# Four attention layers of a graph network: the first block in pieces, the second mixing ahead of the fourth block's scores

## The chip, the cores and the metric

The kernel runs on one core of a Trainium2 chip. The metric is the device time of one execution in microseconds; the time given is the median of the runs. A profiled execution of the same program gives the trace.

## The reference, cut to what matters

A graph of 3125 nodes with 256 features and 50000 edges passes through four networks with a layer norm between them. The second one is what this case is about: four layers, each of which does, with its own number `beta`:

```
h_norm = h * rsqrt(sum(h * h) + eps)
logits = beta * sum(h_norm[src] * h_norm[dst])        # one per edge
m      = segment_max(logits, dst)
ex     = exp(logits - m[dst])
alpha  = ex / (segment_sum(ex, dst)[dst] + eps)
h      = relu(segment_sum(alpha * h[src], dst))
```

So each destination node takes a softmax over its edges, and the mean of its sources' rows with these weights.

## The kernel before

The edges are counted into a dense 3200 x 3200 matrix in DRAM, and layer 0 replaces each count by its logarithm (a very negative number where there is no edge). A layer works through 25 blocks of 128 destination nodes; `w` is the block, `k` its buffer (two in turn; in layer 0 three for the logits). In the code layers are 0 to 3. For a block:

- SyncE loads its 128 x 3200 row block `L` of log counts (`load_counts`).
- TensorE makes the scores, block against all nodes, in eight chunks of 400 columns (`scores`, L1158): six matmuls of float16 high and low parts a chunk, each chunk into one of four PSUM banks. Chunk c may start when VectorE has done with chunk c - 4.
- VectorE adds `beta` times the scores to `L` (`logit`, L1360), takes the row's maximum (L1372) and its negative (L1373).
- ScalarE takes the exponential with the row sum (`exps`, L1228) and rounds it to float16, the high half (L1231). VectorE subtracts to get the low half in four parts (`low`, L1416). In layer 0 the exponential and the high half come in two halves.
- SyncE transposes each half in one DMA (`turn_high` L1093, `turn_low` L1098).
- TensorE mixes: 75 matmuls of the transposed halves with the node rows (`mix`, L1182). VectorE scales the result by the inverse of the row sum (`invert`) and stores it (`finish`, L1434).

Layers 1 to 3 also sum edge features for a later network, six tiles of edges a block. VectorE compares ids into an equality table `same` (`match`, L1380) and makes target rows (`places_part`), TensorE merges with it (`merge`, L1168), ScalarE copies the result (`totals`, L1243), and GpSimd scatters it to DRAM with six indirect DMAs (`scatter`, L1318).

All orders are written out by hand, one program per engine; semaphores join them, and an engine does its instructions strictly in order. The two first parts and the last ones are written out, those between run in a loop of pairs (`for_pairs`). `window_part(w, k)` of TensorE does scores of block w + 2, merge w + 1, mixing w. Part 0 is different: merges 0 and 1, mixing 0, then scores of block 2. VectorE's part w does logits of block w + 2 with the low halves of block w + 1 after its first four chunks, maximum, tables of block w + 2, inversion w + 1, finish w. Ahead of part 0 VectorE has logits of block 0, logits of block 1 with the low halves of block 0 after the sixth chunk, and tables 0 and 1. In part 0 the low halves of block 1 come before the logits of block 2.

Of the kernel before, what the change touches and what calls it, by code (L numbers as in the profile page):

```python
# [13 lines left out]
P = 128  # L14
# [96 lines left out]
class Program:  # L111
# [809 lines left out]
    def attention(self, layer, T, HS, betas, places, ss):  # L921
# [21 lines left out]
        max_ready, exp_ready, e_high, e_low = (self.sem(n + x) for x in ("max", "exp", "ehigh", "elow"))  # L943
        turned_in, merged = self.sem(n + "turned_in"), self.sem(n + "merged")
        carry_in = self.sem(n + "carry_in")
        mixed, done, chain = (self.sem(n + x) for x in ("mixed", "done", "chain"))
        with ExitStack() as ctx:
            L = self.sb(ctx, n + "L", [P, 2 if layer else 3, NPAD])
# [13 lines left out]
            mx, neg, den, rden = (self.sb(ctx, n + x, [P, 2]) for x in ("mx", "neg", "den", "rden"))  # L962
            shares, links = (1, 3) if layer else (2, 4)
            den_of = den.rearrange("p (k h) -> p k h", h=1) if layer else self.sb(ctx, n + "den_of", [P, 2, 2])
            table = self.io["counts"][0:CELLS, :].rearrange("(w p f) o -> w p (f o)", p=P, f=NPAD)
            carry = self.sb(ctx, n + "carry", [P, CARRY])
            norm, next_norm = self.sb(ctx, n + "norm", [P, W]), self.sb(ctx, n + "next_norm", [P, W])
# [56 lines left out]
            def half(h):  # L1024

                return slice(h * NPAD // shares, (h + 1) * NPAD // shares)
# [17 lines left out]
            @block.sync  # L1044
            def _(sp):
                def load_counts(w, k):
                    if layer == 0:
                        for h, done in enumerate((self.front_done, self.back_done)):
                            pairs = sp.value_load(self.need[0:1, h, at(w):at(w) + 1], min_val=64,
                                                  max_val=64 * LATE + 16)  # L1050
                            sp.wait_ge(done, pairs)
                            sp.sem_inc(sp_tick, 1)
                    wait_pos(sp, exp_ready, w - 1 if layer else shares * (w - 2))
                    sp.sem_inc(sp_tick, 1)
                    wait_pos(sp, count_in, 16 * w)
                    sp.sem_inc(sp_tick, 1)
                    sp.dma_start(L[:, buf(w, k), :], table[bass.ds(at(w), 1), :, :]
                                 .rearrange("w p f -> p (w f)"), max_dma_last_dim=PIECE).then_inc(count_in, 16)

                def store_logs(w, k):  # L1060

                    if layer == 0:
                        sp.wait_ge(masked, w + 1)
                        sp.sem_inc(sp_tick, 1)
                        wait_pos(sp, stored, 16 * w)
                        sp.sem_inc(sp_tick, 1)
                        sp.dma_start(table[bass.ds(at(w), 1), :, :].rearrange("w p f -> p (w f)"),
                                     L[:, buf(w, k), :], max_dma_last_dim=PIECE).then_inc(stored, 16)

                def load_edges(w, k):  # L1070
                    if layer == 0:
                        return
                    wait_pos(sp, merged, w - 1)
                    sp.sem_inc(sp_tick, 1)
                    wait_pos(sp, placing, 3 * (w - 1))
                    sp.sem_inc(sp_tick, 1)
                    wait_pos(sp, attr_in, 32 * w)
                    sp.sem_inc(sp_tick, 1)
                    e = group(w) * P
                    sp.dma_start(attr[:, k, :, 0:MUL], self.io["attr64"][bass.ds(e, TABLES * P), :]  # L1080
                                 .rearrange("(q p) c -> p q c", p=P)).then_inc(attr_in, 16)
                    sp.dma_start(ids[:, k, :], self.io["ids"][0:1, bass.ds(e, TABLES * P)]
                                 .to_broadcast([P, TABLES * P])).then_inc(attr_in, 16)

                def turn_high(w, k):

                    wait_pos(sp, turned_in, 32 * w)
                    sp.sem_inc(sp_tick, 1)
                    wait_pos(sp, mixed, w - 1)
                    sp.sem_inc(sp_tick, 1)  # L1090
                    sp.wait_ge(e_high, shares * (w + 1))
                    sp.sem_inc(sp_tick, 1)
                    sp.dma_start_transpose(PT[0][:, k, :, :], parts[0][:, k, :]).then_inc(turned_in, 16)  # L1093

                def turn_low(w, k):
                    sp.wait_ge(e_low, w + 1)
                    sp.sem_inc(sp_tick, 1)
                    sp.dma_start_transpose(PT[1][:, k, :, :], parts[1][:, k, :]).then_inc(turned_in, 16)  # L1098

                def window_part(w, k, ahead=True):  # L1100
                    if ahead:
                        load_counts(w + 3, 1 - k)
                    turn_high(w + 1, 1 - k)
                    if w + 2 < W if isinstance(w, int) else True:
                        load_edges(w + 2, k)
                    turn_low(w + 1, 1 - k)
                    if ahead:
                        store_logs(w + 3, 1 - k)

                load_counts(0, 0)  # L1110
                load_counts(1, 1)
                load_edges(0, 0)
                load_edges(1, 1)
                store_logs(0, 0)
                store_logs(1, 1)
                if layer == 0:
                    load_counts(2, 0)
                turn_high(0, 0)
                turn_low(0, 0)
                if layer:  # L1120
                    load_counts(2, 0)
                store_logs(2, 0)
                run(sp, window_part, W - 3)
                window_part(W - 3, 0, ahead=False)
                window_part(W - 2, 1, ahead=False)
                if layer == 0:
                    sp.wait_ge(stored, 16 * W)

            @block.tensor
            def _(pe):  # L1130
# [41 lines left out]
                def mix(w, k, turns=()):  # L1172
                    if isinstance(w, int) and w == 0:
                        pe.wait_ge(h_low, HALVES)
                    pe.wait_ge(turned_in, 32 * (w + 1))
                    wait_pos(pe, done, w - 1)
                    for t in range(W):
                        if t == W // 2:
                            for j in turns:
                                tail(j)  # L1180
                        for a, b in ((0, 0), (0, 1), (1, 0)):
                            last = nc.tensor.matmul(ps[:, 6 + k, 0:D], PT[a][:, k, t, :], HS[b][:, t, :],  # L1182
                                                    start=(t, a, b) == (0, 0, 0), stop=(t, a) == (W - 1, 1))
                    last.then_inc(mixed, 1)

                def window_part(w, k, ahead=True, turns=()):
                    first = isinstance(w, int) and w == 0
                    if ahead and not first:
                        scores(w + 2)
                    if layer and (w + 1 < W if isinstance(w, int) else True):  # L1190
                        if first:
                            merge(0, 0)
                        merge(w + 1, 1 - k)
                    mix(w, k, turns)
                    if first:
                        scores(2)

                pe.wait_ge(consts, 2 if layer else 1)
                if layer == 0:
# [14 lines left out]
            def _(act):  # L1214
# [8 lines left out]
                def exps(w, k):  # L1223
# [3 lines left out]
                    for h in range(shares):  # L1227
                        nc.scalar.activation(Ex[:, half(h)], L[:, buf(w, k), half(h)], ACT.Exp, bias=neg[:, k:k + 1],  # L1228
                                             accum_out=den_of[:, k, h:h + 1]).then_inc(exp_ready, 1)
                        act.wait_ge(exp_ready, shares * w + h + 1)  # L1230
                        nc.scalar.copy(parts[0][:, k, half(h)], Ex[:, half(h)]).then_inc(e_high, 1)  # L1231

                def logs(w, k):

# [44 lines left out]
                if layer == 0:  # L1279
                    logs(0, 0)  # L1280
                    logs(1, 1)
                exps(0, 0)
                logs_ahead(2, 0)
                exps(1, 1)
                run(act, window_part, W - 3)
# [53 lines left out]
            def _(dve):  # L1339
                def mask(w, k):  # L1340

                    if layer == 0:
                        dve.wait_ge(logged, w + 1)
                        row = L[:, buf(w, k), :]
                        nc.vector.scalar_tensor_tensor(row, row, -NO_EDGE, row, ALU.mult, ALU.min).then_inc(masked, 1)

                def logit(w, k, ahead=False, before=True, lows_after=None):
                    if layer == 0:
                        dve.wait_ge(masked, w + 1)
# [3 lines left out]
                    for c in range(NSC):  # L1353
                        if ahead and c == NSC - 2:
# [4 lines left out]
                        row = L[:, buf(w, k), cols]  # L1359
                        nc.vector.scalar_tensor_tensor(row, ps[:, c % 4, 0:SC], betas[:, layer:layer + 1], row,  # L1360
                                                       ALU.mult, ALU.add).then_inc(logits, 1)
                        if lows_after is not None:
                            if c == lows_after:
                                for part in range(LOWS):
                                    low(w - 1, 1 - k, part)
                        elif c < LOWS and before:
                            low(w - 1, 1 - k, c)
                    if isinstance(w, int) and w == W - 1 and spans:
                        next_sums()
                    dve.wait_ge(logits, NSC * (w + 1))  # L1370
                    t = Tally(chain, 0 if isinstance(w, int) and w == 0 else w * links + 1 - links)
                    t.link(dve, nc.vector.tensor_reduce(mx[:, k:k + 1], L[:, buf(w, k), :], AX.X, ALU.max))  # L1372
                    nc.vector.tensor_scalar(neg[:, k:k + 1], mx[:, k:k + 1], -1.0, None,  # L1373
                                            ALU.mult).then_inc(max_ready, 1)

# [127 lines left out]
                logit(1, 1, True, lows_after=5 if layer else None)  # L1503
                places_part(0, 0)
                places_part(1, 1)
                invert(0, 0)
                if layer == 0:
                    dve.wait_ge(self.kept, 16)
# [756 lines left out]
```

## Time and profile before

| | |
|---|---|
| median of three runs | 3858.47 us (3851.95 to 3865.24) |
| profiled execution | 3860.66 us, span 3858.9 us |
| TensorE matmul busy | 3269.4 us, 85% |
| VectorE busy | 2825.1 us, 73% |
| GpSimd busy | 2373.4 us, 62% |
| ScalarE busy | 1755.7 us, 45% |
| TensorE clock granted over the span | 0.938 of full |

Times in the trace are microseconds from the start of the span. Layer 1 begins at about 1613, layer 2 at 2092 and layer 3 at 2575. Matmuls overlap in the records, so that the start of the next one tells more than the end of one. Idle time in square brackets stands ahead of the instruction, with what ended it.

### The profile page before, as it was taken

The page shows a single profiled execution, that of the slowest core. Times are in us where ns is not written, and L with a number is a line of the kernel's source. Part 1 is how long each engine was busy: PE and PEld are TensorE (multiplying, and loading weights), DVE is VectorE, ACT ScalarE, POOL GpSimd, SP SyncE. Part 2 cuts the span into 40 slices and gives each one's busy share as a digit, 9 for nine tenths or more (in the row PEclk, how much of TensorE's full clock was granted, in tenths as well). Part 3 has the DMA queues.
Part 4 walks back from the last instruction along what each step waited for, and adds up shares of the span by engine and source line. Part 5 has one row for each costly group of instructions (what it writes and reads, how often), then busy time and mean ns, then how long its engine had stood idle before and what let it go on. Part 6 is the DMA issues. An engine that isn't in the chain of part 4 may idle for free. (4 is left out here: it accounts for less than half of the span.)

```text
span 3858.9 us, 69319 instructions
## 1 busy us (share of the span) xinstructions
PE 3269.4 (85%) x19240; PEld 2314.1 (60%) x19240; DVE 2825.1 (73%) x6133; ACT 1755.7 (45%) x3275; POOL 2373.4 (62%) x1790
## 2 busy tenths in 40 slices
PE   2898988987388776889998999988999797788877
PEld 1555555556255454667776677766777555566653
DVE  8677777754576675789897889878988565666664
ACT  1677777774455555533434343443333222222224
POOL 2577777776788885155655555555555525777770
PEclk9899999998699888989999999999999899999997
DMA  9833333343698997699997999979999815556551
GB/s 348 265 75 80 76 76 76 76 74 20 166 214 184 228 227 185 164 216 231 231 232 155 216 227 237 226 147 211 232 232 231 174 43 140 157 159 161 158 150 35
DMA packets 1200277, 649.66 MB, mean 168 GB/s; under 512 B 965330, under 2 KB 1160316, under 8 KB 1198524
## 3 DMA queue, kind: packets, MB, share of 16 engines
q1 hardware_dynamic: 1018188, 490.13, 52.6%
q0 software_dynamic: 164816, 130.66, 19.8%
q10 hardware_dynamic: 17056, 26.51, 2.0%
q8 instruction: 71, 1.16, 0.1%
q14 instruction: 146, 1.20, 0.1%
HBM read 371.18 MB, written 112.08 MB: 125 GB/s over the span
## 5 line engine op out<-in xcount | busy, mean ns | idle before, releaser
L1318 POOL DMA_INDIRECT sums<-l_total,l_place x450 | 746.3, 1658 | 616.8 <-issue 293.7
L1158 PE MATMUL ps<-Thi 128*128 128x400 f16 x1600 | 553.7, 346 | 191.1 <-DVE l_L L1360 177.1
L1182 PE MATMUL ps<-Hhi,l_PThi 128*128 128x256 f16 x2500 | 685.1, 274 | 10.6 <-DMA l_PTlo<-l_elo 10.6
L1182 PE MATMUL ps<-Hlo,l_PThi 128*128 128x256 f16 x2500 | 685.0, 274 | 0.0
L1182 PE MATMUL ps<-Hhi,l_PTlo 128*128 128x256 f16 x2500 | 684.8, 274 | 0.0
L535 PE MATMUL ps<-prod,oh 128*128 128x512 f32 x880 | 507.6, 660 | 80.9 <-ACT prod L480 59.2
L405 POOL DMA_INDIRECT rows<-in_x_blocks,rec x440 | 424.1, 964 | 229.0 <-issue 128.0
L300 POOL DMA_INDIRECT counts<-times,cell x280 | 503.5, 1798 | 92.7 <-issue 90.9
L1158 PE MATMUL ps<-Tlo,Thi 128*128 128x400 f16 x1600 | 552.4, 345 | 0.0
L1158 PE MATMUL ps<-Thi,Tlo 128*128 128x400 f16 x1600 | 551.0, 344 | 0.0
L1360 DVE SCALAR_TENSOR_TENSOR l_L<-ps,betas,l_L 128x400 f32<-128x400 f32 x800 | 478.4, 626 | 94.2 <-PE ps L1158 58.5
L1228 ACT ACTIVATE l_E<-l_L,l_neg 128x3200 f32<-128x3200 f32 (+1 forms) x125 | 303.6, 2429 | 471.4 <-DVE l_neg L1373 471.4
L1879 POOL DMA_INDIRECT h_rows<-rows,h_sd x440 | 416.5, 947 | 140.0 <-issue 114.3
L480 ACT ACTIVATE prod<-rows,ra 128x128 f32<-128x128 f32 x1320 | 427.8, 388 | 0.0
L1416 DVE TENSOR_TENSOR l_elo<-l_E,l_ehi 128x800 f16<-128x800 f32 x400 | 390.3, 982 | 30.8 <-ACT l_ehi L1231 30.6
L1158 PEld LDWEIGHTS ps<-Thi 128*128 (+1 forms) x1600 | 161.0, 101 | 341.9 <-DVE l_L L1360 181.9
L1372 DVE TENSOR_REDUCE l_mx<-l_L 128x1 f32<-128x3200 f32 x100 | 348.6, 3486 | 3.3
L1907 PE MATMUL ps<-h_msg,h_oh 128*128 128x256 f32 x880 | 254.8, 414 | 110.9 <-ACT h_msg L1920 107.6
L1920 ACT ACTIVATE h_msg<-h_pre 128x512 f32<-128x512 f32 x220 | 138.5, 630 | 422.7 <-DVE h_pre L1957 420.3
L537 PEld LDWEIGHTS ps<-prod,oh 128*128 128x128 f32 x880 | 177.9, 202 | 231.1 <-issue 231.1
L1231 ACT CAST l_ehi<-l_E 128x3200 f16<-128x3200 f32 (+1 forms) x125 | 290.7, 2325 | 3.9
L476 ACT ACTIVATE prod<-rows,ra 128x256 f32<-128x256 f32 x440 | 218.9, 498 | 126.6 <-DMA rows<-in_x_blocks,rec 94.1
(244 smaller groups left out, 5760.2 us busy)
## 6 DMA issues: line engine op xcount, KB each, us to landing
l_L<-counts SPq DMA_DIRECT2D x100, 1600.0 KB
counts<-l_L SPq DMA_DIRECT2D x25, 1600.0 KB, 6.8
l_ids<-in_ids SPq DMA_DIRECT2D x75, 384.0 KB
h_attr<-in_attr SPq DMA_DIRECT2D x220, 128.0 KB
counts<-zeros ACTq DMA_DIRECT2D x13, 1600.0 KB, 18.0
counts<-zeros SPq DMA_DIRECT2D x12, 1600.0 KB, 27.3
l_attr<-in_attr SPq DMA_DIRECT2D x75, 192.0 KB
sums<-l_total,l_place POOLq DMA_INDIRECT x450
```

The source lines that it names most:

```text
L300: pool.indirect_dma_start(out=self.io["counts"], out_offset=bass.IndirectOffsetOnAxis(ap=self.cell[:, t:t + 1], axis=0), in_=self.times[:, ...
L405: pool.indirect_dma_start(out=rows[:, k, q, :], out_offset=None, in_=io["x_blocks"], in_offset=bass.IndirectOffsetOnAxis(ap=rec[:, k, q, 0 ...
L480: last_op = nc.scalar.activation(prod[:, r, D + (m - 1) * P:D + m * P].rearrange("p (c i) -> p c i", c=2), both, ACT.Copy, scale=ra[:, b % ...
L535: nc.tensor.matmul(out[:, 0:512], oh[:, r, :], prod[:, r, 0:512], start=q == 0, stop=q == 1)
L1158: last = nc.tensor.matmul(ps[:, c % 4, 0:SC], T[a][:, t, q], T[b][:, t, cols], start=(t, a, b) == (0, 0, 0), stop=(t, a) == (1, 1))
L1182: last = nc.tensor.matmul(ps[:, 6 + k, 0:D], PT[a][:, k, t, :], HS[b][:, t, :], start=(t, a, b) == (0, 0, 0), stop=(t, a) == (W - 1, 1))
L1228: nc.scalar.activation(Ex[:, half(h)], L[:, buf(w, k), half(h)], ACT.Exp, bias=neg[:, k:k + 1], accum_out=den_of[:, k, h:h + 1]).then_inc( ...
L1318: pool.indirect_dma_start(out=self.io["sums"], out_offset=bass.IndirectOffsetOnAxis(ap=place[:, k, q:q + 1], axis=0), in_=total[:, k, q, : ...
L1360: nc.vector.scalar_tensor_tensor(row, ps[:, c % 4, 0:SC], betas[:, layer:layer + 1], row, ALU.mult, ALU.add).then_inc(logits, 1)
L1372: t.link(dve, nc.vector.tensor_reduce(mx[:, k:k + 1], L[:, buf(w, k), :], AX.X, ALU.max))
L1416: ins = nc.vector.tensor_tensor(parts[1][:, k, cols], Ex[:, cols], parts[0][:, k, cols], ALU.subtract)
L1879: pool.indirect_dma_start(out=rows[:, k, q, :], out_offset=None, in_=io["rows3"], in_offset=bass.IndirectOffsetOnAxis(ap=sd[:, k, q, 0:1], ...
```

## The change

In layers 1 to 3 only, and there for the first two blocks:

- Block 0's maximum is taken chunk by chunk (`part_max`), each one chunk behind the logits, and then over the eight results.
- Its exponential, high half and low half come in two pieces, of 13 and 12 tiles of 128 columns (1664 and 1536), with own semaphores. The two row sums are added ahead of `invert(0, 0)`. The four parts of the low half become two.
- SyncE issues four transposes for block 0 in place of two: high and low of the first piece, then high and low of the second. Mixing 0 waits for the second pair only ahead of its fourteenth tile.
- TensorE's part 1 does merge 2 and mixing 1 first, and then the scores of block 3, as part 0 did already with block 2.

```diff
+            front, rest = W // 2 + 1, slice((W // 2 + 1) * P, NPAD)
...
+                    for x, ready in ((0, first_high), (1, first_low)):
+                        sp.wait_ge(ready, 1)
+                        sp.dma_start_transpose(PT[x][:, 0, 0:front, :],
+                                               parts[x][:, 0, 0:front * P]).then_inc(first_in, 16)
+                    for x, ready in ((0, e_high), (1, e_low)):
+                        sp.wait_ge(ready, 1)
+                        sp.dma_start_transpose(PT[x][:, 0, front:W, :], parts[x][:, 0, rest]).then_inc(turned_in, 16)
...
+                    split = layer and isinstance(w, int) and w == 0
+                    if split:
+                        pe.wait_ge(first_in, 32)
+                    else:
+                        pe.wait_ge(turned_in, 32 * (w + 1))
                     wait_pos(pe, done, w - 1)
                     for t in range(W):
+                        if split and t == front:
+                            pe.wait_ge(turned_in, 32)
...
                     first = isinstance(w, int) and w == 0
-                    if ahead and not first:
+                    behind = isinstance(w, int) and w <= (1 if layer else 0)
+                    if ahead and not behind:
                         scores(w + 2)
...
                     mix(w, k, turns)
-                    if first:
-                        scores(2)
+                    if behind:
+                        scores(w + 2)
...
+                def first_exps():
+                    act.wait_ge(max_ready, 1)
+                    for h, cols, ready, high in ((0, slice(0, front * P), first_exp, first_high),
+                                                 (1, rest, exp_ready, e_high)):
+                        nc.scalar.activation(Ex[:, cols], L[:, 0, cols], ACT.Exp, bias=neg[:, 0:1],
+                                             accum_out=den_first[:, h:h + 1]).then_inc(ready, 1)
+                        act.wait_ge(ready, 1)
+                        nc.scalar.copy(parts[0][:, 0, cols], Ex[:, cols]).then_inc(high, 1)
...
+                def part_max(c):
+                    f = FIRST_CHUNKS[layer][c]
+                    nc.vector.tensor_reduce(mx_of[:, c:c + 1], L[:, 0, f * SC:(f + 1) * SC], AX.X,
+                                            ALU.max).then_inc(first_max, 1)
+                def first_lows():
+                    for cols, high, ready in ((slice(0, front * P), first_high, first_low), (rest, e_high, e_low)):
+                        dve.wait_ge(high, 1)
+                        nc.vector.tensor_tensor(parts[1][:, 0, cols], Ex[:, cols], parts[0][:, 0, cols],
+                                                ALU.subtract).then_inc(ready, 1)
...
+                        if layer and isinstance(w, int) and w == 0 and c:
+                            dve.wait_ge(logits, c)
+                            part_max(c - 1)
...
+                        part_max(NSC - 1)
+                        dve.wait_ge(first_max, NSC)
+                        t.link(dve, nc.vector.tensor_reduce(mx[:, 0:1], mx_of[:], AX.X, ALU.max))
```

## Rows read from the trace of the kernel before

**Rows 1.** Stretches of layer 1 (us): TensorE busy us, granted clock, DMA share, GB/s

```profile
1613.00:1713.00 100.00, 80.11 (x519) 0.86 0.90 201
1713.00:2041.00 328.00, 328.00 (x2510) 1.00 1.10 232
```

**Rows 2.** TensorE in order of time, layer 1: start, length, what, idle ahead

```profile
1645.82 2.82 PE L1168 MATMUL ps<-l_attr,l_same 128*128 128x65 f32 x12 [10.57 <-DVE l_same L1380]
1649.26 2.82 PE L1168 MATMUL ps<-l_attr,l_same 128*128 128x65 f32 x12 [0.63 <-DVE l_same L1380]
1651.88 0.42 PE L1182 MATMUL ps<-Hhi,l_PThi 128*128 128x256 f16 x1
...
1661.32 0.33 PE L1158 MATMUL ps<-Thi 128*128 128x400 f16 x1
...
1669.44 0.33 PE L1158 MATMUL ps<-Thi 128*128 128x400 f16 x1
...
1678.91 0.52 PE L1158 MATMUL ps<-Thi 128*128 128x400 f16 x1 [5.24 <-DVE l_L L1360]
...
1686.39 1.45 PE L1168 MATMUL ps<-l_attr,l_same 128*128 128x65 f32 x12
...
1695.86 0.33 PE L1158 MATMUL ps<-Thi 128*128 128x400 f16 x1
...
1713.45 0.33 PE L1158 MATMUL ps<-Thi 128*128 128x400 f16 x1
```

**Rows 3.** VectorE in order of time, layer 1

```profile
1621.09 3.57 DVE L1360 SCALAR_TENSOR_TENSOR l_L<-ps,betas,l_L 128x400 f32<-128x400 f32 x6 [0.80 <-DMA l_L<-counts]
1625.04 0.63 DVE L1360 SCALAR_TENSOR_TENSOR l_L<-ps,betas,l_L 128x400 f32<-128x400 f32 x1 [0.38 <-PE ps L1158]
...
1626.72 3.48 DVE L1372 TENSOR_REDUCE l_mx<-l_L 128x1 f32<-128x3200 f32 x1
...
1636.41 3.70 DVE L1416 TENSOR_TENSOR l_elo<-l_E,l_ehi 128x800 f16<-128x800 f32 x4 [2.51 <-ACT l_ehi L1231]
...
1646.79 0.95 DVE L1391 TENSOR_REDUCE l_earlier<-l_first 128x6 f32<-128x768 f32 x1
...
1670.31 3.49 DVE L1372 TENSOR_REDUCE l_mx<-l_L 128x1 f32<-128x3200 f32 x1
...
1673.91 0.96 DVE L1380 TENSOR_TENSOR l_same<-l_ids,p_srcf 128x768 f32<-128x768 int32 x1
...
1680.91 0.63 DVE L1360 SCALAR_TENSOR_TENSOR l_L<-ps,betas,l_L 128x400 f32<-128x400 f32 x1
1681.45 0.98 DVE L1416 TENSOR_TENSOR l_elo<-l_E,l_ehi 128x800 f16<-128x800 f32 x1
1682.35 0.63 DVE L1360 SCALAR_TENSOR_TENSOR l_L<-ps,betas,l_L 128x400 f32<-128x400 f32 x1
```

**Rows 4.** ScalarE in order of time: layer 0 in halves, layer 1 whole

```profile
1512.67 1.63 ACT L1228 ACTIVATE l_E<-l_L,l_neg 128x1600 f32<-128x1600 f32 x1 [6.84 <-DVE l_neg L1373]
...
1517.60 1.53 ACT L1231 CAST l_ehi<-l_E 128x1600 f16<-128x1600 f32 x1
...
1630.43 2.96 ACT L1228 ACTIVATE l_E<-l_L,l_neg 128x3200 f32<-128x3200 f32 x1 [3.94 <-DVE l_neg L1373]
```

**Rows 5.** SyncE's DMA queue in order of time: start and length of issue

```profile
1640.31 3.87 SPq L1098 DMA_TRANSPOSE l_PTlo<-l_elo  x1
```

**Rows 6.** Stretches in layers 2, 3 and 1, columns as in rows 1

```profile
2130.30:2132.30 2.00, 2.00 (x11) 0.50 0.61 112
2613.00:2617.00 4.00, 4.00 (x21) 0.50 0.63 176
...
1679.00:1685.00 6.00, 5.50 (x17) 0.50 1.07 289
```

**Rows 7.** TensorE's first scores in layers 2 and 3

```profile
2092.45 0.51 PE L1158 MATMUL ps<-Thi 128*128 128x400 f16 x1 [3.34 <-POOL l_attr L1302]
...
2574.92 0.51 PE L1158 MATMUL ps<-Thi 128*128 128x400 f16 x1 [8.05 <-POOL l_attr L1302]
```

More of the change, by code:

```diff
@@ L945, in attention @@
         carry_in = self.sem(n + "carry_in")
+        first_exp, first_high, first_low, first_in, first_max, first_den = (self.sem(n + x) for x in (
+            "first_exp", "first_high", "first_low", "first_in", "first_max", "first_den"))
         mixed, done, chain = (self.sem(n + x) for x in ("mixed", "done", "chain"))
@@ L964, in attention @@
             den_of = den.rearrange("p (k h) -> p k h", h=1) if layer else self.sb(ctx, n + "den_of", [P, 2, 2])
+            mx_of, den_first = self.sb(ctx, n + "mx_of", [P, NSC]), self.sb(ctx, n + "den_first", [P, 2])
+            front, rest = W // 2 + 1, slice((W // 2 + 1) * P, NPAD)
             table = self.io["counts"][0:CELLS, :].rearrange("(w p f) o -> w p (f o)", p=P, f=NPAD)
@@ L1117, in _ @@
                     load_counts(2, 0)
-                turn_high(0, 0)
-                turn_low(0, 0)
-                if layer:
+                    turn_high(0, 0)
+                    turn_low(0, 0)
+                else:
[6 more added lines that the diff above has]
+                        sp.dma_start_transpose(PT[x][:, 0, front:W, :], parts[x][:, 0, rest]).then_inc(turned_in, 16)
                     load_counts(2, 0)
@@ L1174, in mix @@
                         pe.wait_ge(h_low, HALVES)
-                    pe.wait_ge(turned_in, 32 * (w + 1))
+                    split = layer and isinstance(w, int) and w == 0
+                    if split:
+                        pe.wait_ge(first_in, 32)
+                    else:
+                        pe.wait_ge(turned_in, 32 * (w + 1))
                     wait_pos(pe, done, w - 1)
                     for t in range(W):
+                        if split and t == front:
+                            pe.wait_ge(turned_in, 32)
                         if t == W // 2:
@@ L1281, in _ @@
                     logs(1, 1)
-                exps(0, 0)
+                if layer:
+                    first_exps()
+                else:
+                    exps(0, 0)
                 logs_ahead(2, 0)
@@ L1361, in logit @@
                                                        ALU.mult, ALU.add).then_inc(logits, 1)
+                        if layer and isinstance(w, int) and w == 0 and c:
+                            dve.wait_ge(logits, c)
+                            part_max(c - 1)
                         if lows_after is not None:
                             if c == lows_after:
-                                for part in range(LOWS):
-                                    low(w - 1, 1 - k, part)
+                                first_lows()
                         elif c < LOWS and before:
@@ L1371, in logit @@
                     t = Tally(chain, 0 if isinstance(w, int) and w == 0 else w * links + 1 - links)
-                    t.link(dve, nc.vector.tensor_reduce(mx[:, k:k + 1], L[:, buf(w, k), :], AX.X, ALU.max))
+                    if layer and isinstance(w, int) and w == 0:
+                        part_max(NSC - 1)
+                        dve.wait_ge(first_max, NSC)
+                        t.link(dve, nc.vector.tensor_reduce(mx[:, 0:1], mx_of[:], AX.X, ALU.max))
+                    else:
+                        t.link(dve, nc.vector.tensor_reduce(mx[:, k:k + 1], L[:, buf(w, k), :], AX.X, ALU.max))
                     nc.vector.tensor_scalar(neg[:, k:k + 1], mx[:, k:k + 1], -1.0, None,
@@ L1505, in _ @@
                 places_part(1, 1)
+                if layer:
+                    dve.wait_ge(exp_ready, 1)
+                    dve.wait_ge(first_exp, 1)
+                    nc.vector.tensor_tensor(den[:, 0:1], den_first[:, 0:1], den_first[:, 1:2],
+                                            ALU.add).then_inc(first_den, 1)
+                    dve.wait_ge(first_den, 1)
                 invert(0, 0)
```

## The prediction

> **What bounds the kernel now.** I read the stretches first. In the steady part of an attention layer TensorE is busy for the whole of 328 us, at full granted clock; in the first 100 us of the same layer it is busy for 80.1 us, at 0.86 of the clock [rows 1]. So a layer runs at TensorE's pace, and what is to be won or lost lies in its first blocks, which alone the change touches. I take layer 1; layers 2 and 3 show the same waits within 0.1 us, and where they differ I say so.
>
> Then TensorE in order of time [rows 2]. It waits 10.57 us until VectorE has the first equality table (`same`), and 0.63 us for the second; the first mixing starts straight behind, at 1651.88, without a wait for a transpose. Scores of block 2 run from 1661.32, of block 3 from 1669.44. After four chunks of block 3, which fill the four PSUM banks, TensorE waits 5.24 us for VectorE's first logit of block 3. Merge 2 begins at 1686.39, scores of block 4 at 1695.86, and mixing 2 ends where scores of block 5 begin, at 1713.45.
>
> VectorE explains both waits [rows 3]. Its program order is logits of blocks 0 and 1 with the low halves of block 0 between them, maximum of block 1, tables 0 and 1, later logits of block 2, maximum of block 2 (1670.31, 3.49 us), table 2 (1673.91), and only then logits of block 3. Its own idle time in the first stretch is 2.51 us before the low halves, where it waits for the high half from ScalarE, and 2 x 0.38 us between logits.
>
> **Part 1, the first block.** The maximum in pieces adds instructions. From 3.49 us for 3200 elements and 0.95 us for 768 [rows 3] a reduction costs 1.04 ns per element and 0.15 us fixed, so one of 400 takes 0.57 us. Neighbours without a dependency overlap by about 0.09 us: a logit at 1680.91 is followed by a low half at 1681.45 and that by the next logit at 1682.35. A pair of logit and partial maximum so takes 0.54 + 0.49 = 1.03 us. First to second logit 0.59, six pairs 6.2, then the rest (a partial maximum beside the last logit, the last partial maximum, the maximum of eight, the negation, each about one fixed cost and its wait) 2.0: 8.8 us from the first logit. Before, it is 1630.43 - 1621.09 = 9.3 us to the exponential [rows 3, 4]. The negated maximum comes 0.5 us earlier. A full 1.12 us per pair, with no overlap, would make it nothing; the most is bounded below.
>
> ScalarE works in two pieces. Layer 0 shows halves of 1600: first exponential 1512.67, second cast over at 1517.60 + 1.53 = 1519.13, so 6.46 us in all, against 1636.41 - 1630.43 = 6.0 for the whole row, to the first subtraction [rows 3, 4]. The high half is complete 0.5 us later relative to its start, which uses up the gain of the maximum: it ends where it did. But the first 1664 columns are ready 3.4 us after the start, and VectorE can subtract them (1664 x 1.04 ns + 0.15 = 1.9 us) in its 2.51 us of idleness. Behind the complete high half only 1536 columns are left, 1.75 us in place of 3.70 [rows 3]. VectorE then reaches everything behind it 1.85 us earlier, less a few hundredths for the extra waits: 1.8 us. It cannot be more than 3.27 us (all its idle time there) less the net work added (0.5 to 1.0 us), 2.3 to 2.8 us; if nothing overlaps and a piece is late it is 1.0 us. I take 1.8 and keep 1.0 and 2.6.
>
> What waits for that is merge 0, merge 1 and mixing 0, so the first mixing goes from 1651.88 to about 1650.1. The split transposes do not set it: the low one is issued at 1640.31, as the last of the two [rows 5], and mixing 0 did not wait for it. The four pieces are issued from about 1633.5 to 1638.4, the last 1.9 us ahead of that one, so two more fixed costs on the DMA queue stay hidden. If a piece landed as much as 8 us late it would begin to cost. The queue behind them, loading of blocks 2 and 3, moves earlier too and is needed only at 1662. The denominator sum is one small VectorE instruction (0.15 us) with its waits ahead of `invert(0)`, whose result is needed after mixing 0; behind it stand the low halves of block 1, needed by mixing 1 some 20 us later. Nothing.
>
> **Part 2, the order of mixing 1 and scores 3.** What TensorE now issues after scores 2 is merge 2. Merge 2 waits for table 2, which VectorE makes only behind the whole maximum of block 2. Counted from the start of scores 2, that table is complete at 1673.91 + 0.96 - 1661.32 = 13.6 us, while scores 2 end after 8.1 [rows 2, 3]. TensorE has nothing in between: a new wait of 5.5 us. Before, four chunks of scores 3 stood in it.
>
> The old wait does not go. Scores 4 now follow scores 3 directly, as scores 3 followed scores 2, and VectorE still does maximum, table, inversion and finish between two blocks' logits. TensorE fills four banks with block 4 and waits the same 5.2 us for VectorE. In before, start of scores 2 to the fifth chunk of scores 3 is 1678.91 - 1661.32 = 17.6 us; for blocks 3 and 4 it is 17.9, since VectorE now carries the low halves of block 2 between its logits. Adding up, from the start of scores 2 to the end of mixing 2:
> before 17.6 + 7.5 (rest of scores 3) + 9.5 (merge and mixing 1) + 8.1 + 9.5 = 52.2, the trace's 1713.45 - 1661.32 = 52.1;
> after 13.6 + 9.5 + 17.9 + 7.5 + 9.5 = 58.0.
> That is 5.8 us more: the wait of 5.5 and 0.3.
>
> Then the clock. After the 5.24 us wait the granted clock was 0.50 in the next 6 us [rows 6]; that is the 1.2 GHz level, and in before it hid behind VectorE. Merge 2 and mixing 1 have no such cover. Nearest is merge 1 with mixing 0, also behind a wait: 1661.32 - 1649.26 = 12.06 us against 1695.86 - 1686.39 = 9.47 when warm [rows 2], 2.6 us more. Of that mixing 0 has 1.25, where its clock stays low for about 2.5 us; in layers 2 and 3 the clock is at 0.50 for 2.0 and 4.0 us of mixing 0 [rows 6], which makes 2.3 and 3.3. Mean 2.8 us. Below, the cold merge alone is 2.82 - 1.45 = 1.4, and 0 if the clock held; above, layer 3's 3.3, which the 6 us at 0.50 after the 5.24 us wait would not exceed (half of 6 is 3.0).
>
> The Trainium skill, "TensorE: Matmul & The Clock Gate", section "HAM oscillation — how this bites in real kernels", says that a wait between bursts of matmuls, if it is not short, returns the array to the cold level, and does so each time. By that rule the new wait costs its length and the cold restart, as the trace agrees at 0.50; a reader who took the wait alone would be 8.4 us lower over three layers.
>
> **The sum.** Per layer -1.8 + 5.5 + 0.3 + 2.8 = +6.8 us; three layers +20.4. The profiled execution took 3860.66 us (span 3858.9), so 3881.1 on its scale; it lies 2.2 us over the median of 3858.47, where I put the prediction: 3879 us, 0.5% slower. What follows in a layer runs at TensorE's pace and gives nothing back.
>
> **Rivals.**
> A. The moved mixing fills the old wait, and the change is faster. For it: TensorE does sit idle 5.24 us in scores 3 while transposed data of block 1 are there. It holds only if table 2 is ready when scores 2 end. Then -1.8 - 5.5 a layer, -22 us: 3836 us. Against: the 13.6 us above, from the program order on VectorE. From a table 5.5 us earlier on it decides. 6%.
> B. The clock does not fall in the new wait, or recovers during merge 2: +4.0 a layer, 3870.5 us. Against: 0.50 after each such wait. 9%.
> C. GpSimd's scatters hide part. Layer 3's first scores waited 8.05 us for GpSimd, layer 2's 3.34 [rows 7]; so GpSimd ended layer 2 up to 4.7 us after TensorE. If the slip of TensorE falls into that, the loss shrinks by 4.7: 3874 us. Against: the slip is in the first blocks, and GpSimd waits for merges there too, so it slips as well. 10%. The same lateness could arise in another layer, +4.7 us: 3884 us, inside my range.
> D. Some head cost (a late transpose piece, no overlap) leaves part 1 at nothing or worse: +8.6 a layer, 3884 us. Part of the forecast's 75%.
>
> **Range and chances.** Sizes of the likeliest case: 5.8 + 1.4 - 2.6 = 4.6 to 5.8 + 3.3 - 1.0 = 8.1 a layer, 3872 to 3883; with C on either side and a spread of some us between runs 3867 to 3889. A measurement of this kernel tells 0.3%, 11.6 us, from no change: the bound is 3870. Faster is A, 6%; within 0.3% are half of B, some of C and of unforeseen gains, 12%; slower 82%.
>
> **What would show it.** In the profile after: the wait ahead of merge 0 shorter than 10.57 us by 1.8; a wait of about 5.5 us ahead of merge 2, put down to `same`; merge 2 taking 2.8 us in place of 1.45, and a mixing 1 longer than before; the wait of 5.2 us for VectorE still there, now in scores 4. The prediction is wrong if merge 2 follows scores 2 without a wait, or if scores 4 run through.

## The result, and the profile after

The changed kernel takes 3885.41 us (median of six runs, 3879.24 to 3897.78) against 3861.84 us of the kernel before in runs beside it: ratio 1.0067, 95% interval 1.0044 to 1.0089. It is slower by 23.6 us. The forecast was 3879 us, slower than before by 20.4 us.

The profiled execution took 3883.72 us, 23.1 more than the one of before. Stretches of layer 1 in the changed kernel, columns as in [rows 1]; layer 1 begins 4.6 us later here, in code that the change doesn't touch:

```profile
1618.00:1718.00 100.00, 77.32 (x455) 0.81 0.81 190
1718.00:2046.00 328.00, 328.00 (x2524) 1.00 1.08 230
```

The steady part is as it was: TensorE is busy throughout at the full clock. The loss lies in the first 100 us, which have less busy time (77.3 us in place of 80.1) and a lower mean clock (0.81 in place of 0.86).

TensorE of the changed kernel in order of time, layer 1, as in [rows 2] (L1179 is merge, L1199 mixing, L1169 scores):

```profile
1648.04 2.82 PE L1179 MATMUL ps<-l_attr,l_same 128*128 128x65 f32 x12 [9.15 <-DVE l_same L1431]
...
1654.11 0.42 PE L1199 MATMUL ps<-Hhi,l_PThi 128*128 128x256 f16 x1
...
1663.68 0.33 PE L1169 MATMUL ps<-Thi 128*128 128x400 f16 x1
...
1677.28 2.82 PE L1179 MATMUL ps<-l_attr,l_same 128*128 128x65 f32 x12 [5.32 <-DVE l_same L1431]
1679.90 0.42 PE L1199 MATMUL ps<-Hhi,l_PThi 128*128 128x256 f16 x1
...
1690.21 0.33 PE L1169 MATMUL ps<-Thi 128*128 128x400 f16 x1
...
1708.09 0.52 PE L1169 MATMUL ps<-Thi 128*128 128x400 f16 x1 [5.54 <-DVE l_L L1404]
...
1715.96 1.45 PE L1179 MATMUL ps<-l_attr,l_same 128*128 128x65 f32 x12
...
1725.43 0.33 PE L1169 MATMUL ps<-Thi 128*128 128x400 f16 x1
```

Three things are to be seen. The wait ahead of merge 0 is 9.15 us in place of 10.57, only 1.4 us shorter, because TensorE also reaches it 0.7 us earlier: block 0's maximum is done sooner and VectorE frees the banks of block 1's scores sooner. A second wait, 5.32 us, stands ahead of merge 2, put down to the table `same`, and behind it merge 2 takes 2.82 us where merge 3 takes 1.45. And the old wait of 5.24 us has not gone: it is 5.54 us, in the scores of block 4. The granted clock around merge 2 (layers 1, 2, 3; the figure behind the bracket is the clock):

```profile
1674.00:1684.00 10.00, 6.72 (x32) 0.50 0.51 107
2162.00:2169.00 7.00, 4.40 (x21) 0.51 0.40 35
2647.00:2657.00 10.00, 7.49 (x35) 0.50 0.61 134
```

VectorE in the first block of layer 1, as in [rows 3] (L1381 partial maxima, L1421 the maximum of eight, L1388 the low halves in two pieces):

```profile
1625.42 1.18 DVE L1404 SCALAR_TENSOR_TENSOR l_L<-ps,betas,l_L 128x400 f32<-128x400 f32 x2 [0.34 <-DMA l_L<-counts]
1626.52 0.56 DVE L1381 TENSOR_REDUCE l_mx_of<-l_L 128x1 f32<-128x400 f32 x1
1626.99 0.62 DVE L1404 SCALAR_TENSOR_TENSOR l_L<-ps,betas,l_L 128x400 f32<-128x400 f32 x1
1627.54 0.56 DVE L1381 TENSOR_REDUCE l_mx_of<-l_L 128x1 f32<-128x400 f32 x1
...
1633.69 0.16 DVE L1421 TENSOR_REDUCE l_mx<-l_mx_of 128x1 f32<-128x8 f32 x1
...
1637.49 2.62 DVE L1388 TENSOR_TENSOR l_elo<-l_E,l_ehi 128x1664 f16<-128x1664 f32 x1
1640.57 1.76 DVE L1388 TENSOR_TENSOR l_elo<-l_E,l_ehi 128x1536 f16<-128x1536 f32 x1 [0.45 <-ACT l_ehi L1259]
...
1643.45 3.49 DVE L1423 TENSOR_REDUCE l_mx<-l_L 128x1 f32<-128x3200 f32 x1
```

Taken from starts in the two traces, mean of the three layers, in us:

| step | before | after | forecast |
|---|---|---|---|
| first logit to mixing 0 | 30.8 | 28.7 (-2.1) | -1.8 |
| mixing 0 | 9.6 | 10.0 (+0.4) | 0 |
| start of scores 2 to end of mixing 2 | 51.8 | 60.8 (+9.0) | +8.6 |
| of it, scores 2 to merge 2 | | 13.6 | 13.6 |
| of it, merge 2 to scores 3 (layers 1, 2, 3) | 9.5 warm | 12.9, 11.7, 13.2 | 12.3 |
| of it, scores 3 to fifth chunk of scores 4 | | 17.9 | 17.9 |

The 9.5 us of before stand for merge 2 to scores 4, its place in the old order. The sum is +7.3 us a layer, 22 us in all.

The layers as a whole became 7.4, 3.2 and 7.1 us longer (layer 3 up to its last mixing matmul), and 4.6 us of the 23.1 between the two profiled executions lie ahead of layer 1. Layer 2 lengthened less because in the profiled execution of before its end was late by GpSimd's scatters (8.05 us at the start of layer 3 [rows 7]; here 3.60).

### The profile page after: what moved, and what is told of

It is laid out like the page before. It is cut to its first block and busy times, and to the rows that moved or that the text cites. A ratio compares the mean times of both kernels' runs of the same rounds, so it can differ in the third digit from the quotient of the medians.

```text
span 3882.0 us, 69346 instructions
## 1 busy us (share of the span) xinstructions
PE 3281.9 (85%) x19240; PEld 2319.7 (60%) x19240; DVE 2827.3 (73%) x6154; ACT 1756.9 (45%) x3284; POOL 2374.2 (61%) x1790
## 5 line engine op out<-in xcount | busy, mean ns | idle before, releaser
L1169 PE MATMUL ps<-Thi 128*128 128x400 f16 x1600 | 554.2, 346 | 184.3 <-DVE l_L L1404 174.3
L1199 PE MATMUL ps<-Hhi,l_PThi 128*128 128x256 f16 x2500 | 687.5, 275 | 10.6 <-DMA l_PTlo<-l_elo 10.6
L1199 PE MATMUL ps<-Hlo,l_PThi 128*128 128x256 f16 x2500 | 687.3, 275 | 0.0
L1199 PE MATMUL ps<-Hhi,l_PTlo 128*128 128x256 f16 x2500 | 686.8, 275 | 0.0
L1169 PE MATMUL ps<-Tlo,Thi 128*128 128x400 f16 x1600 | 553.9, 346 | 0.0
L1169 PE MATMUL ps<-Thi,Tlo 128*128 128x400 f16 x1600 | 552.4, 345 | 0.0
L1246 ACT ACTIVATE l_E<-l_L,l_neg 128x3200 f32<-128x3200 f32 (+1 forms) x122 | 294.7, 2416 | 513.3 <-DVE l_neg L1424 513.3
L1467 DVE TENSOR_TENSOR l_elo<-l_E,l_ehi 128x800 f16<-128x800 f32 x388 | 379.9, 983 | 25.5 <-ACT l_ehi L1249 25.1
L1169 PEld LDWEIGHTS ps<-Thi 128*128 (+1 forms) x1600 | 161.2, 101 | 339.1 <-DVE l_L L1404 184.1
L1423 DVE TENSOR_REDUCE l_mx<-l_L 128x1 f32<-128x3200 f32 x97 | 338.2, 3486 | 3.2
L1249 ACT CAST l_ehi<-l_E 128x3200 f16<-128x3200 f32 (+1 forms) x122 | 282.1, 2312 | 3.8
L1199 PEld LDWEIGHTS ps<-Hhi,l_PThi 128*128 128x128 f16 x2500 | 251.2, 100 | 42.7 <-issue 7.1
```

Source lines behind the costliest of these rows:

```text
L1169: last = nc.tensor.matmul(ps[:, c % 4, 0:SC], T[a][:, t, q], T[b][:, t, cols], start=(t, a, b) == (0, 0, 0), stop=(t, a) == (1, 1))
L1467: ins = nc.vector.tensor_tensor(parts[1][:, k, cols], Ex[:, cols], parts[0][:, k, cols], ALU.subtract)
```

## Experiments

Times are medians; each ratio is against the kernel before in runs of the same job (3857.63 us for the first four, 3864.74 us for the others).

**Part 1 alone.**

```diff
-                    behind = isinstance(w, int) and w <= (1 if layer else 0)
+                    behind = isinstance(w, int) and w <= 0
```

> Part 1 alone: block 0 in pieces, the order of mixing 1 as before. My theory: from the first logit of block 0 to mixing 0 it takes 28.7 us in place of 30.8, as in the changed kernel (-2.1 a layer), all of TensorE's later waits are those of the kernel before, so 6 us faster over three layers, ratio 0.998 to 0.999. Rival (the pieces cost something later, by their DMAs or the changed phase): equal or slower than before.

3854.53 us, ratio 0.9990, 0.9981 to 0.9999. TensorE in layer 1 of this kernel:

```profile
1644.21 2.82 PE L1179 MATMUL ps<-l_attr,l_same 128*128 128x65 f32 x12 [9.14 <-DVE l_same L1431]
...
1677.62 0.52 PE L1169 MATMUL ps<-Thi 128*128 128x400 f16 x1 [5.17 <-DVE l_L L1404]
```

The first wait is as short as in the changed kernel, and the second is the old one in its old place. Part 1 is a small gain, 3 us with an interval from almost nothing to 7; -2.1 a layer, 6 us, fits in it.

**Part 2 alone**, in the kernel before:

```diff
-                    if ahead and not first:
+                    behind = isinstance(w, int) and w <= (1 if layer else 0)
+                    if ahead and not behind:
                         scores(w + 2)
...
-                    if first:
-                        scores(2)
+                    if behind:
+                        scores(w + 2)
```

> Part 2 alone: mixing 1 ahead of the scores of block 3, block 0 whole as before. My theory: a wait of 5.3 us ahead of merge 2, put down to the table, merge 2 and mixing 1 2 to 4 us longer from the cold clock, and the wait of 5.5 us in scores 4 in place of scores 3: +9.0 a layer, +27 us, ratio 1.007. Rival (the loss in the changed kernel comes from the pieces together with the order): no more than +15 us.

3888.36 us, ratio 1.0077, 1.0064 to 1.0090: +30 us. TensorE, layer 1:

```profile
1671.95 2.82 PE L1168 MATMUL ps<-l_attr,l_same 128*128 128x65 f32 x12 [5.32 <-DVE l_same L1381]
...
1684.63 0.33 PE L1158 MATMUL ps<-Thi 128*128 128x400 f16 x1
...
1702.51 0.52 PE L1158 MATMUL ps<-Thi 128*128 128x400 f16 x1 [5.54 <-DVE l_L L1361]
```

The whole loss is in the order, without any help from the pieces. From merge 2 to scores 3 it takes 12.7, 12.9 and 12.7 us in the three layers.

**The table ahead of the maximum.** The changed kernel, with `same` of block 2 made within its logits:

```diff
+                        if layer and isinstance(w, int) and w == 2 and c == 4:
+                            match(w, k)
...
-                        match(w, k)
+                        if not (isinstance(w, int) and w == 2):
+                            match(w, k)
```

> The changed kernel, with VectorE making table 2 after the fifth logit of block 2 and no longer behind its maximum. Rival A's condition: the table is there when scores 2 end. My theory (the old wait moves on to block 4 and does not go): no wait ahead of merge 2, no cold merge and mixing 1, so 5.3 + 3.1 + some 0.5 less a layer than the changed kernel; but 5.5 us of wait in scores 4 as there. So -26 us against the changed kernel and -2 to -8 us against before, ratio 0.998 to 1.000. Rival A (mixing 1 fills the old wait, it goes): -22 us or more against before, ratio 0.994.

3853.79 us, ratio 0.9985, 0.9977 to 0.9994. TensorE, layer 1:

```profile
1666.18 1.45 PE L1179 MATMUL ps<-l_attr,l_same 128*128 128x65 f32 x12
1667.47 0.27 PE L1199 MATMUL ps<-Hhi,l_PThi 128*128 128x256 f16 x1
...
1693.61 0.52 PE L1169 MATMUL ps<-Thi 128*128 128x400 f16 x1 [5.61 <-DVE l_L L1404]
```

This is the run that decides against rival A. Its condition is met: merge 2 follows scores 2 with no wait and is warm. Yet the kernel is only where part 1 alone is (0.9990), not 22 us below before, since the wait for VectorE's logits is still there, in scores 4. The start of scores 2 to the end of mixing 2 takes 52.5 us in each layer, and 52.3, 51.2 and 51.2 us with part 1 alone. So the loss was the wait for the table and the cold clock behind it, and moving mixing 1 wins nothing even where it is free.

**TensorE kept busy in the new wait.** The changed kernel, with 30 extra matmuls (their results are overwritten):

```diff
+                        if isinstance(w, int) and w == 1:
+                            for x in range(30):
+                                nc.tensor.matmul(ps[:, 7, 0:SC], T[0][:, 0, 0:P], T[0][:, 0, 0:SC], start=True,
+                                                 stop=True)
                         merge(w + 1, 1 - k)
```

> The changed kernel with 30 extra matmuls of 400 columns in the new wait ahead of merge 2, into the PSUM bank that mixing 1 overwrites; they take 5.0 us of the 5.3. The wait's length stays and TensorE stays busy. My theory (the cold clock is a cost of its own, 3.1 us a layer from merge 2 to scores 3): merge 2 and mixing 1 in 9.5 us, total -9 us against the changed kernel, so +13 us against before, ratio 1.0035. Rival (the slow merge and mixing come from the DMA transposes or GpSimd running beside them, not from the clock): no gain, ratio 1.006 to 1.007.

3870.38 us, ratio 1.0032, 1.0020 to 1.0045. TensorE, layer 1, and its clock in the stretch from merge 2:

```profile
1671.21 1.55 PE L1179 MATMUL ps<-l_attr,l_same 128*128 128x65 f32 x12 [0.24 <-DVE l_same L1435]
1672.60 0.27 PE L1199 MATMUL ps<-Hhi,l_PThi 128*128 128x256 f16 x1
...
1680.79 0.33 PE L1169 MATMUL ps<-Thi 128*128 128x400 f16 x1
...
1698.67 0.51 PE L1169 MATMUL ps<-Thi 128*128 128x400 f16 x1 [5.54 <-DVE l_L L1408]
```

```profile
1671.00:1681.00 10.00, 9.79 (x89) 1.00 0.81 196
```

Merge 2 to scores 3 is 9.6 us in all three layers, in place of 12.9, 11.7 and 13.2, with the transpose of the next high half and GpSimd's scatters still running beside it (DMA share 0.81). The ratio lies 0.35 points below the changed kernel's, some 13 us; the three layers' stretches make 9 of them, and the intervals of the two ratios leave room for the rest. So the cold clock is a cost of its own, 3.3 us in layer 1, and it went when TensorE had other matmuls to do in the wait. Its size can be read from the rows of the changed kernel: the granted clock stayed at 0.50 for 7.0, 4.3 and 7.5 us from the start of merge 2, and half of that, the work lost at half the clock, is 3.5, 2.2 and 3.7 us, what merge 2 and mixing 1 took more.

**Mixing 0 ahead of merges 0 and 1**, without the pieces: the wait that part 1 shortens is one for the tables, not for the data that part 1 makes sooner.

```diff
                         if first:
+                            mix(w, k, turns)
                             merge(0, 0)
                         merge(w + 1, 1 - k)
-                    mix(w, k, turns)
+                    if not (layer and first):
+                        mix(w, k, turns)
```

> The kernel before with one edit: in layers 1 to 3 mixing 0 goes ahead of merges 0 and 1, so that it waits for its transposes and no longer for the tables. My theory: it starts when the low transpose has landed, some 6 us earlier than before, but on the cold clock for 8 to 10 us, so it takes 12 us, and merges 0 and 1 behind it warm 1.3 us each; scores of block 2 begin 0 to 2 us a layer earlier, ratio 0.9985 to 1.000. Rival (the clock comes back as soon as the mixing runs): 3 to 4 us a layer, ratio 0.997.

3854.59 us, ratio 0.9973, 0.9962 to 0.9984. The gain I expected was too low and the rival held: in layer 1 mixing 0 now waits 10.93 us for its transpose and then takes 9.7 us, not 12. In the three layers the clock was up again 3.2, 2.9 and 4.8 us after its start, and not 8 to 10.

```profile
1647.53 0.37 PE L1182 MATMUL ps<-Hhi,l_PThi 128*128 128x256 f16 x1 [10.93 <-DMA l_PTlo<-l_elo]
```

**The same with the pieces** (part 1 alone and the edit above).

> Part 1 alone (pieces, old order of mixing 1), and mixing 0 ahead of merges 0 and 1. My theory: the pieces hardly pay while the tables set the start of mixing 0, and pay in full once its own data set it: it starts about 18.2 us after block 0's first logit in place of 28.7, lasts 11 to 12 us on a clock that is cold at first, and the scores of block 2 start some 5.8 us earlier than with the pieces alone, 7 to 8 us a layer in all, -23 us against before, ratio 0.994. Rival (VectorE's chain to block 2 is as long as TensorE's): no more than -3 us a layer, ratio 0.997.

3841.17 us, ratio 0.9939, 0.9924 to 0.9954: 23.6 us faster than before, as expected; the changed kernel's ratio is 1.28 points higher. TensorE, layer 1:

```profile
1641.98 0.37 PE L1199 MATMUL ps<-Hhi,l_PThi 128*128 128x256 f16 x1 [5.29 <-DMA l_PTlo<-l_elo]
...
1654.87 0.33 PE L1169 MATMUL ps<-Thi 128*128 128x400 f16 x1
...
1672.38 0.52 PE L1169 MATMUL ps<-Thi 128*128 128x400 f16 x1 [5.17 <-DVE l_L L1406]
```

The wait falls to 5.29 us, and now it is one for the split transposes. The pieces, worth 3 us alone, are worth 13 us on top of the run before. By the traces they bring the start of scores 2, counted from block 0's first logit, forward by 5.8, 7.0 and 7.1 us, 20 in all; in the profiled executions 4 of these were lost again at the start of layer 2, which waited 7.47 us for GpSimd in place of 3.29.

**Scores 2 drawn into what is left.** The kernel of the last run, with chunks 0 and 1 of scores 2 ahead of mixing 0, chunks 2 and 3 behind it, 4 to 7 behind the merges, and block 1's low halves between block 2's logits on VectorE (the edit is shown against the changed kernel):

```diff
                         if first:
+                            scores(2, range(0, 2))
                             mix(w, k, turns)
+                            scores(2, range(2, 4))
                             merge(0, 0)
...
-                    if layer and isinstance(w, int) and w == 0:
-                        for part in range(LOWS):
-                            low(1, 1, part)
-                        logit(2, 0, ahead, before=False)
-                    else:
-                        logit(w + 2, k, ahead)
+                    logit(w + 2, k, ahead)
```

> As the last, and block 2's work pulled ahead: chunks 0 and 1 of scores 2 ahead of mixing 0, chunks 2 and 3 behind it, then merges 0 and 1, then chunks 4 to 7; VectorE does the low halves of block 1 between the logits of block 2. My theory: TensorE's wait of 9.1 us is filled down to some 2.5 us, the clock stays up for mixing 0, and block 2's maximum begins 37 to 38 us after block 0's first logit in place of 49.2: -9 to -12 us a layer, -27 to -36 us, ratio 0.991 to 0.993. Rival (the wait for VectorE in scores 3 grows by what is won ahead): no more than pieces_mix_first, 0.994.

3839.62 us, ratio 0.9937, 0.9919 to 0.9954. No better than the last, and my 27 to 36 us were wrong; the rival held. TensorE, and VectorE's table of block 2, layer 1:

```profile
1643.26 0.37 PE L1199 MATMUL ps<-Hhi,l_PThi 128*128 128x256 f16 x1 [3.30 <-DMA l_PTlo<-l_elo]
...
1674.66 0.52 PE L1169 MATMUL ps<-Thi 128*128 128x400 f16 x1 [7.42 <-DVE l_L L1408]
```

```profile
1673.11 0.17 DVE L1462 TENSOR_TENSOR l_place<-l_spot,p_home 128x6 int32<-128x6 f32 x1 [2.29 <-DMA sums<-l_total,l_place]
```

Two things of the expectation failed. The clock did not stay up: TensorE waited only 3.30, 3.35 and 2.97 us ahead of mixing 0, and yet the clock stood at 0.50 until 5.9, 3.0 and 6.0 us after its start, so that mixing 0 took 11.0, 9.6 and 11.1 us, up to 1.5 us more than in the last run. Block 2's maximum so began 39.4, 38.1 and 39.2 us after block 0's first logit, where 37 to 38 were expected and the last run had 40.6, 39.3 and 40.7. And what was won there, 1.2 to 1.6 us, did not reach TensorE: VectorE, come earlier, stands 2.29 us in layer 1 (2.46 and 2.23 in the others) for the scatters of block 0, and the wait in scores 3 grew from 5.17 to 7.42 us.

**A GpSimd subtraction beside VectorE**, in the kernel before, for the odd 2.62 us above:

```diff
+            beside = self.sb(ctx, n + "beside", [P, 5, D], F16)
...
+                    if isinstance(w, int) and w == 0:
+                        pool.wait_ge(placed, 2)
+                        nc.gpsimd.tensor_tensor(beside[:], HS[0][:, 0:5, :], HS[0][:, 5:10, :], ALU.subtract)
```

> The kernel before, and in layers 1 to 3 one extra GpSimd subtraction of 1280 elements (2.6 us) that starts with VectorE's low halves of block 1 (3.70 us for four, TensorE is in mixing 0 and waits for none of it). Theory (a VectorE instruction with two SBUF inputs stands still while a GpSimd tensor instruction runs, as the front low half seemed to: 2.62 and 2.78 us in place of 1.89): the first of the four takes over 3 us, the four 6 us. Rival (the front low half was slowed by the DMA transposes or by ScalarE on the same rows): 3.7 us as before. Total time the same, ratio 1.000, as 6.8 us of VectorE's idleness follow.

3869.04 us, ratio 1.0003, 0.9989 to 1.0017. VectorE and GpSimd, layer 1:

```profile
1655.32 2.59 DVE L1432 SCALAR_TENSOR_TENSOR l_rden<-l_mx,l_rden 128x1 f32<-128x1 f32 x1
1657.94 3.70 DVE L1420 TENSOR_TENSOR l_elo<-l_E,l_ehi 128x800 f16<-128x800 f32 x4
```

```profile
1655.29 2.60 POOL L1313 TENSOR_TENSOR l_beside<-Hhi 128x1280 f16<-128x1280 f16 x1 [19.11 <-DVE l_place L1411]
```

It was not the low halves that met it but the instruction ahead of them, of one element, with two SBUF inputs: 2.59 us in place of 0.16, until GpSimd's ended, in all three layers. The low halves took 3.70 us as before, since GpSimd had ended. So the theory holds, on another instruction than the one expected.

## Why the prediction was right

Point by point, in the order of the prediction.

- **Part 1** was 1.8 us a layer and measured 2.1. A slip of 0.1 lies in its own working: 3.70 less 1.75 is 1.95, not 1.85. The rest of the difference is a high half complete 0.2 us earlier where it was to end where it did. The exponential starts 8.65 us after the first logit, where 8.8 was worked out, with logits and partial maxima 1.02 us apart (1.03). The high half is complete 15.1 us after the first logit, 15.3 before; and 1.76 us of subtraction stand behind it, as forecast. The front low half took 2.62, 1.89 and 2.78 us in the three layers in place of 1.9. That was not foreseen (the last section has its cause); it stayed without effect as VectorE waited for ScalarE anyway (0.45 us left in layer 1).
- **The split transposes** cost nothing: the last of them is issued 18.2 us after the first logit (19.2 before), 1.0 us earlier where 1.9 was forecast, and no mixing 0 waited for one until it was moved ahead of the merges.
- **Part 2** was +5.8 us for the waits, 5.5 of it the new one, which measured 5.32. The table's time (13.6) and the stretch from scores 3 to the fifth chunk of scores 4 (17.9) came out as worked from VectorE's program order.
- **The clock** was 2.8 us, taken from merge 1 and mixing 0 of before; measured 3.1 (3.5, 2.2, 3.7), and the run with 30 extra matmuls shows that it is the clock. Two of the three layers lie above the 3.3 that was given as the most: the clock was to be low for some 6 us, and it was for 7.0 and 7.5. Mixing 0 took 0.4 us more, most of it in layer 2: that is the clock too, 0.50 in the trace until 4.4 us after its start, in place of 2.0 before. The sum had nothing for it.
- **Rival A** fell on its condition, as argued, and the run with the early table shows more: with the condition met it still gives nothing. Its 5.5 us for the filled wait was wrong, as the sum of part 2 already implied. **Rival B** fell on the clock rows. **Rival C** can be seen in the profiled pair (layer 2, 3.2 us longer and not 7.4), but the medians can't tell: their +23.6 us lie nearer to the 22 of the starts in the traces, and the interval of 17 to 34 us holds 18 as well. **Rival D** did not occur.

The sum missed by 3 us in 23, which is inside the interval (0.44% to 0.89% is 17 to 34 us). By the starts in the traces the clock cost 2 us more than was summed (0.9 behind the new wait, 1.2 in mixing 0) and part 1 gave 0.9 us more, so the two misses partly cancel: that much of the agreement is luck, and what is left of the 3 us can't be told from the spread of the runs. The mechanism, a new wait for the table, the old wait moved and not removed, and the clock behind, was as forecast.

## What to carry to other kernels

Where two engines hand blocks to each other, ask of each wait what the other engine must do between two blocks, and count it again in the new place. TensorE's wait for VectorE's next logits was 5.2 to 5.6 us in nine of the ten kernels here and longer in the tenth, wherever it stood; the wait for block 0's data, in contrast, could be shortened, by making the data sooner and taking the tables out of its way. Before work is moved ahead, look through everything that goes with it: here mixing 1 was free to go and the merge written in front of it was not, and mixing 0, which did pay, stood behind merges in just the same way. The new gap of 5.3 us on TensorE cost its length and 2.2 to 3.7 us more, since the work behind it was TensorE's own.

## What the runs showed of the hardware

In these runs a VectorE instruction with two SBUF inputs stood still while a GpSimd subtraction ran. Of the eighteen front low halves in the six kernels with pieces, the seven with no GpSimd subtraction beside them took 1.89 us; the eleven that overlapped with one, by 0.27 to 1.04 us, took 2.02 to 2.80 us, longer by the overlap less 0.13 to 0.15 us. In layer 1 of the changed kernel GpSimd's row shows it:

```profile
1625.44 12.93 POOL L1337 TENSOR_TENSOR Hlo<-X,Hhi 128x1280 f16<-128x1280 f32 x5 [6.95 <-ACT Hhi L1306]
```

It ends at 1638.37, 0.88 us into the low half that took 2.62 us. Beside the same subtractions the logits (one input in PSUM, 0.62 us) and the partial maxima (one input, 0.56 us) were not slowed. The Trainium skill, "GPSIMD Engine Reference", section "1. Specifications", says that GpSimd's way into SBUF is shared with VectorE and contended by VectorE instructions with two SBUF inputs; the trace agrees, and shows that the wait is nearly whole, 2.43 of 2.60 us for one element.
